# When partial sums that GpSimd makes are added up in a state-space scan

## The chip, the cores and the metric

The kernel runs on one core of one Trainium2 chip. A core has five engines with a queue of instructions each: TensorE (PE in the rows; its weight loads are PEld) for matrix products, VectorE (DVE), ScalarE (ACT), GpSimd (POOL) and SyncE (SP), which issues transfers between memory and the core. Each queue is worked off in order, and engines wait for each other by semaphores. TensorE, VectorE and ScalarE share an accumulator memory, PSUM; GpSimd works on the core's other memory, SBUF. The metric is the time of one execution on the device in microseconds; less is better.

## The reference

Two layers on 2 x 1024 tokens of 512 values. The change touches one part of the first: the selective scan of a Mamba block. For every channel (1024), every batch element (2) and every one of 16 states it runs a recurrence over the 1024 tokens, weighs it with C and sums over the states:

```python
def step(state, inp):
    u, dlt, Bs, Cs = inp
    dA = jnp.exp(dlt.reshape(b, NC, DPG)[..., None] * A_g)
    du = (dlt * u).reshape(b, NC, DPG)
    state = dA * state + du[..., None] * Bs[:, :, None, :]
    y = jnp.einsum('bgdn,bgn->bgd', state, Cs).reshape(b, D_INNER)
    return (state, y)
...
y = y + x.transpose(0, 2, 1) * D_param
y = y * jax.nn.silu(z)
```

Before it stand a normalisation, the input projection, a short convolution and the step sizes; behind it the output projection, a feed-forward layer on selected tokens, causal attention and a mixture of experts. None of these is changed.

## The kernel before

The kernel is written engine by engine, with every wait written out. The stages follow each other: `project_in`, `selective_scan`, `mix_out`, then ranking, feed-forward, attention, experts and the final combination. A barrier and a freeing of semaphores lie between stages.

`selective_scan` works in 16 **rounds**: 8 tiles of 128 channels by 2 batch elements (c, b in the code, g = 2c + b). A round has 16 **slots**, one for each state n. A tile is 128 channels x 1024 tokens. For each state:

- ScalarE makes `decay` = exp(delta * a) in PSUM (line 608; two buffers).
- GpSimd makes `inp` = du * B, with B spread over the partitions by a transfer (line 635; four buffers).
- VectorE runs the recurrence `h` along the tokens in one instruction (line 659; four buffers).
- TensorE **spreads** C over the partitions into `ps_c` with two matmuls against a 0/1 matrix (line 711). There is one `ps_c`, so spread n + 1 waits until product n has read it.
- The product of `h` with C: for twelve states VectorE makes it straight from `ps_c` (`hc`, line 687; four buffers). For states 3, 7, 11 and 15 (`ON_POOL`) ScalarE first copies `ps_c` to `c_sb` (line 595) and GpSimd makes the product (`hcp`, line 627; two buffers).
- TensorE **adds** the product to `ps_y` with matmuls against the identity (line 723; the profile has four records for each addition, two for each half of the tokens). `ps_y` is one accumulator for the round: state 0 starts it, state 15 ends it.

After the last addition VectorE **finishes** the round: line 667 adds u * D into `ps_y`, line 671 multiplies by the gate. The finish of a round stands on VectorE behind the product of state 1 of the next. TensorE may start the next sum (addition 0) only after that, which is the wait for `fin_ok` in slot 1.

TensorE's order is what matters here. In slot n it issues spread n + 1 and then one addition; which, the list `ADDED` says: states 0, 1, 2 in slots 1 to 3, each one slot late, then in slots 4 to 6 the states 4, 5, 6, in slot 7 state 3, in slots 8 to 10 their own states, in slot 11 state 7, and so on; slot 15 has state 11, and state 15 is added in slot 0 of the next round. So each slot has one spread and one addition behind it, and the products of states 3, 7 and 11 are added four slots after their own. `added` gives VectorE and GpSimd the place of a state in that list: the count of `sum_ok` from which a buffer of `hc` or `hcp` may be written again.

The orders of the other engines that touch this: VectorE has recurrence n + 1 ahead of product n. ScalarE copies `ps_c` of a GpSimd state n behind the `decay` of state n + 2. GpSimd makes product n behind `inp` of state n + 3.

Of the kernel before, what the change touches and what calls it, by code (L numbers as in the profile page):

```python
# [461 lines left out]
def selective_scan(nc, a, w_out):  # L462
# [8 lines left out]
    N = D_STATE  # L471
    ON_POOL = (3, 7, 11, 15)
    ON_DVE = [n for n in range(N) if n not in ON_POOL]
    ND, NP, RP = len(ON_DVE), len(ON_POOL), 2
    ADDED = [0, 1, 2]
    for n in range(4, N):
        ADDED.append(n - 4 if n in ON_POOL else n)
    ADDED.append(N - 1)


    def done_dve(m):
        return sum(1 for n in ON_DVE if n <= m) if m >= 0 else -sum(1 for n in ON_DVE if n > m + N)

    def done_pool(m):
        return sum(1 for n in ON_POOL if n <= m) if m >= 0 else -sum(1 for n in ON_POOL if n > m + N)

    def added(g, n, back):
        return Z + g * N + (0 if back else N) + ADDED.index(n) + 1
    with Scope(nc, "scan") as s:
# [37 lines left out]
        def over_groups(eng, group):  # L527

            group(0, 0, None, (0, 1))
            with eng.Fori(0, NC_T - 1) as c:  # L530
                group(c, 1, (c, 0), (c + 1, 0))
                group(c + 1, 0, (c, 1), (c + 1, 1))
            group(NC_T - 1, 1, (NC_T - 1, 0), None)
# [161 lines left out]
        @block.tensor  # L695
        def _(pe):
            nc.tensor.nop().then_inc(sum_ok, N)
            pe.wait_ge(consts, Z + 4 * 16)
            pe.wait_ge(sel_ok, Z + 1)

            def spread(c, b, n):

                if n == 0:
                    pe.wait_ge(g_in[b], Z + (c + 1) * G_LOADS * 16)
                g = c * B + b
                if (n - 1) % N in ON_POOL:
                    pe.wait_ge(c_copied, Z + g * NP + done_pool(n - 1))
                else:
                    pe.wait_ge(hc_ok, Z + g * ND + done_dve(n - 1) + NH_)
                for half in range(L // 512):  # L710
                    last = nc.tensor.matmul(ps_c[:, half * 512:half * 512 + 512], sel[:, n % 4, :],  # L711
                                            cs[:, b, n // 4, half * 512:half * 512 + 512], start=True, stop=True)
                last.then_inc(c_full, 1)

            def add_up(g, n):
                if n in ON_POOL:
                    pe.wait_ge(hcp_ok, Z + g * NP + done_pool(n) + RP)
                    part = hcp[:, ON_POOL.index(n) % RP, :]
                else:
                    pe.wait_ge(hc_ok, Z + g * ND + done_dve(n) + NH_)  # L720
                    part = hc[:, ON_DVE.index(n) % R, :]
                for half in range(L // 512):
                    last = nc.tensor.matmul(ps_y[:, half * 512:half * 512 + 512], ident[:, :],  # L723
                                            part[:, half * 512:half * 512 + 512], start=(n == 0), stop=(n == N - 1))
                last.then_inc(sum_ok, 1)

            def group(c, b, before, after):
                g = c * B + b
                if not before:
                    spread(c, b, 0)  # L730

                for n in range(N):
                    if n + 1 < N:
                        spread(c, b, n + 1)
                    elif after:
                        spread(*after, 0)
                    if n == 0 and before:
                        add_up(g - 1, N - 1)
                    if n == 1:
                        pe.wait_ge(fin_ok, Z + g + FIN)  # L740
                    if n:
                        add_up(g, ADDED[n - 1])

            over_groups(pe, group)
            add_up(NC_T * B - 1, N - 1)

# [1772 lines left out]
def build(nc, a):  # L2519

    def weights(stack, name, k, n):
        return stack.enter_context(nc.sbuf_tensor(f"ahead_{name}", [P, k, n], F32))

    project_in(nc, a)
    with ExitStack() as st:
        w_out = weights(st, "w_out", NC_T, D)
        selective_scan(nc, a, w_out)
        mix_out(nc, a, w_out)
    with ExitStack() as st:
        w1_hi, w1_lo = weights(st, "w1_hi", KD, DF), weights(st, "w1_lo", KD, DF)  # L2530
        rank_tokens(nc, a, w1_hi, w1_lo)
        select_ffn(nc, a, w1_hi, w1_lo)
    attend_in(nc, a)
    with ExitStack() as st:
        w_o, wg, wu = (weights(st, n, KD, D) for n in ("w_o", "wg_s", "wu_s"))
        wd = weights(st, "wd_s", I_SH // P, D)
        attend(nc, a, ((w_o, "w_o"), (wg, "wg_s"), (wu, "wu_s"), (wd, "wd_s")))
        attend_out(nc, a, w_o)
        shared_ffn(nc, a, wg, wu, wd)
    route_tokens(nc, a)  # L2540
    experts(nc, a)
    combine(nc, a)
# [81 lines left out]
```

## Time and profile before

| what | us |
|---|---|
| median of 3 runs (lowest 2942.16, highest 2944.88) | 2944.18 |
| profiled execution | 2944.88 |
| its span, first to last instruction | 2943.2 |
| TensorE busy in the span | 2277.0 |
| VectorE busy | 1769.1 |
| GpSimd busy | 1114.3 |
| ScalarE busy | 1064.5 |

No engine is busy throughout, because the stages have different limits; the scan, some 824 us of the span, has its own. A row of a timeline gives start, duration, engine, line, operation, result <- operands with shapes, how many instructions were merged, and in brackets for how long the engine was idle before and what ended that. Rows of windows give the busy time of each engine in a stretch, the share of TensorE's clock that was granted (PEclk: 1.00 is the full clock) and the use of the DMA engines. Matmuls are pipelined: a row's duration reaches to the result of its last matmul, and the next may start before that.

### The profile page before, as it was taken

The page shows a single profiled execution, that of the slowest core. Times are in us where ns is not written, and L with a number is a line of the kernel's source. Part 1 is how long each engine was busy: PE and PEld are TensorE (multiplying, and loading weights), DVE is VectorE, ACT ScalarE, POOL GpSimd, SP SyncE. Part 2 cuts the span into 40 slices and gives each one's busy share as a digit, 9 for nine tenths or more (in the row PEclk, how much of TensorE's full clock was granted, in tenths as well). Part 3 has the DMA queues.
Part 4 walks back from the last instruction along what each step waited for, and adds up shares of the span by engine and source line. Part 5 has one row for each costly group of instructions (what it writes and reads, how often), then busy time and mean ns, then how long its engine had stood idle before and what let it go on. Part 6 is the DMA issues. An engine that isn't in the chain of part 4 may idle for free. (4 is left out here: it accounts for less than half of the span.)

```text
span 2943.2 us, 32229 instructions
## 1 busy us (share of the span) xinstructions
PE 2277.0 (77%) x9729; PEld 1344.6 (46%) x9729; DVE 1769.1 (60%) x2277; ACT 1064.5 (36%) x1515; POOL 1114.3 (38%) x614
## 2 busy tenths in 40 slices
PE   7999847777777777590799497899997697089991
PEld 3444312222222222280555375454545576079991
DVE  4778769999999999666000442566754321234443
ACT  4444434444444444311210210355553211056660
POOL 1112368998989898404000201000000221423335
PEclk9999979999999999895899698699998799589996
DMA  3444386868678685546200445444525320478876
GB/s 142 162 161 161 124 281 197 252 212 262 216 236 244 204 263 194 191 144 241 94 29 11 162 186 203 131 155 148 188 73 182 127 73 32 174 264 278 280 264 250
DMA packets 245272, 528.91 MB, mean 180 GB/s; under 512 B 22724, under 2 KB 77140, under 8 KB 244532
## 3 DMA queue, kind: packets, MB, share of 16 engines
q1 hardware_dynamic: 233028, 486.23, 49.6%
q0 software_dynamic: 12144, 41.43, 3.7%
q8 instruction: 53, 0.87, 0.1%
q14 instruction: 47, 0.39, 0.0%
HBM read 367.75 MB, written 159.57 MB: 179 GB/s over the span
## 5 line engine op out<-in xcount | busy, mean ns | idle before, releaser
L635 POOL TENSOR_TENSOR scan_inp<-scan_du,scan_b_bc 128x1024 f32<-128x1024 f32 x256 | 594.1, 2352 | 54.4 <-DMA scan_b_bc<-s_b 51.5
L659 DVE TENSOR_TENSOR_SCAN scan_h<-scan_decay,scan_inp 128x1024 f32<-128x1024 f32 x256 | 576.8, 2272 | 36.6 <-POOL scan_inp L635 36.2
L608 ACT ACTIVATE scan_decay<-scan_delta,scan_a_cur 128x1024 f32<-128x1024 f32 x256 | 286.2, 1118 | 406.5 <-DVE scan_h L659 403.0
L723 PE MATMUL scan_ps_y<-scan_hc,scan_ident 128*128 128x512 f32 x768 | 385.3, 626 | 27.9 <-DVE scan_y L671 27.9
L711 PE MATMUL scan_ps_c<-scan_cs,scan_sel 96*128 96x512 bf16 x512 | 160.2, 395 | 213.2 <-DVE scan_hc L687 180.6
L1607 ACT ACTIVATE att_p<-att_ps_s 128x512 f32<-128x512 f32 (+3 forms) x384 | 172.9, 491 | 174.8 <-PE att_ps_s L1528 112.0
L687 DVE TENSOR_TENSOR scan_hc<-scan_h,scan_ps_c 128x1024 f32<-128x1024 f32 x192 | 228.3, 1189 | 1.5 <-PE scan_ps_c L711 1.5
L711 PEld LDWEIGHTS scan_ps_c<-scan_cs,scan_sel 96*128 96x128 bf16 x512 | 35.4, 99 | 417.4 <-DVE scan_hc L687 345.3
L723 PEld LDWEIGHTS scan_ps_y<-scan_hc,scan_ident 128*128 128x128 f32 x768 | 151.1, 199 | 162.0 <-issue 102.3
L2413 DVE TENSOR_TENSOR moe_wgu_lo<-moe_wgu,moe_wgu_hi 128x1024 fp32r<-128x1024 f32 x62 | 73.2, 1222 | 208.6 <-ACT moe_wgu_hi L2338 208.6
L627 POOL TENSOR_TENSOR scan_hcp<-scan_h,scan_c_sb 128x1024 f32<-128x1024 f32 x64 | 150.5, 2352 | 76.7 <-DVE scan_h L659 44.8
L1634 DVE CUSTOM_DVE_ANT_0 att_junk<-att_ps_a,att_mask 128x128 f32<-128x128 f32 (+3 forms) x256 | 120.3, 486 | 90.9 <-PE att_ps_a L1505 90.5
L1505 PE MATMUL att_ps_a<-att_kT,att_q 96*128 96x512 f32 (+3 forms) x384 | 149.8, 430 | 26.4 <-DMA att_kT<-s_k 21.9
L1525 PE MATMUL att_ps_s<-att_q,att_kT 98*128 98x512 f32 (+3 forms) x384 | 145.0, 400 | 7.7 <-DMA att_q<-att_shift_rows 4.5
L2397 POOL TENSOR_TENSOR moe_wd_lo<-moe_wd,moe_wd_hi 128x1024 fp32r<-128x1024 f32 x31 | 74.4, 2401 | 198.7 <-ACT moe_wd_hi L2359 198.7
L273 PE MATMUL proj_ps_a<-proj_xnT,proj_w_in 128*128 128x512 f32 x320 | 140.7, 599 | 2.9 <-ACT proj_z L371 2.1
L273 PE MATMUL proj_ps_v<-proj_xnT,proj_w_in 128*128 128x512 f32 x288 | 129.2, 598 | 9.7 <-DVE proj_c_res L432 9.7
L1109 DVE TENSOR_TENSOR ffn_y<-ffn_ps_y,ffn_b 128x512 f32<-128x512 f32 x8 | 5.5, 692 | 199.9 <-PE ffn_ps_y L1076 199.9
L244 POOL CAST proj_c_mid<-proj_c_res 128x512 bf16<-128x512 f32 x32 | 21.7, 679 | 267.7 <-DVE proj_c_res L432 267.7
L723 PE MATMUL scan_ps_y<-scan_hcp,scan_ident 128*128 128x512 f32 x256 | 120.6, 592 | 0.6 <-POOL scan_hcp L627 0.6
L1480 POOL DMA_DIRECT2D s_xs<-att_zeros x30 | 21.7, 734 | 252.1 <-DVE att_oT L1664 252.1
L1632 DVE TENSOR_REDUCE att_top<-att_ps_a 128x1 f32<-128x512 f32 x128 | 88.0, 688 | 39.5 <-PE att_ps_a L1505 38.4
(304 smaller groups left out, 4870.4 us busy)
## 6 DMA issues: line engine op xcount, KB each, us to landing
scan_b_bc<-s_b SPq DMA_DIRECT2D x256, 512.0 KB, 10.2
s_xs<-att_zeros POOLq DMA_DIRECT2D x31, 512.0 KB, 7.3
moe_xs<-s_xs SPq DMA_DIRECT2D x31, 512.0 KB, 5.4
moe_wgu<-in_wg SPq DMA_DIRECT2D x31, 512.0 KB, 3.8
moe_wgu<-in_wu SPq DMA_DIRECT2D x31, 512.0 KB, 4.7
moe_wd<-in_wd SPq DMA_DIRECT2D x31, 512.0 KB, 4.8
s_ys<-moe_y SPq DMA_DIRECT2D x31, 512.0 KB, 5.2
scan_cs<-s_c SPq DMA_DIRECT2D x48, 256.0 KB, 15.1
```

What stands on the lines that cost most here:

```text
L273: last = nc.tensor.matmul(dst, w_in[:, k, m * P:(m + 1) * P], xnT[:, ch, k, :], start=(k == 0), stop=(k == KD - 1))
L608: nc.scalar.activation(decay[:, n % RD, :], delta[:, b, :], ACT.Exp, scale=a_cur[:, b, n:n + 1]).then_inc(exp_ok, 1)
L627: nc.gpsimd.tensor_tensor(hcp[:, j % RP, :], h[:, n % NH_, :], c_sb[:, j % RP, :], ALU.mult).then_inc(hcp_ok, 1)
L635: nc.gpsimd.tensor_tensor(inp[:, n % R, :], du[:, b, :], b_bc[:, k, :], ALU.mult).then_inc(inp_ok, 1)
L659: nc.vector.tensor_tensor_scan(h[:, n % NH_, :], decay[:, n % RD, :], inp[:, n % R, :], 0.0, ALU.mult, ALU.add).then_inc(scan_ok, 1)
L687: nc.vector.tensor_tensor(hc[:, j % R, :], h[:, n % NH_, :], ps_c[:, :], ALU.mult).then_inc(hc_ok, 1)
L711: last = nc.tensor.matmul(ps_c[:, half * 512:half * 512 + 512], sel[:, n % 4, :], cs[:, b, n // 4, half * 512:half * 512 + 512], start=Tru ...
L723: last = nc.tensor.matmul(ps_y[:, half * 512:half * 512 + 512], ident[:, :], part[:, half * 512:half * 512 + 512], start=(n == 0), stop=(n ...
L1505: nc.tensor.matmul(ps_a[:, bank(g, ring(j)), 0:n], q[0:K_ROWS, n_buf, h, t * P:(t + 1) * P].bitcast(F32R), kT[0:K_ROWS, n_buf, h, k:k + n] ...
L1525: last = nc.tensor.matmul(ps_s[:, k % NS, lo:hi], kT[:, b, h, kb * P:(kb + 1) * P].bitcast(F32R), q[:, b, h, half * CH + lo:half * CH + hi ...
L1607: nc.scalar.activation(p[:, step % 2, h, lo:hi], ps_s[:, k % NS, lo:hi], ACT.Exp, scale=SCALE).then_inc(exp_ok, 1)
L1634: nc.vector.tensor_tensor_reduce(junk[:, j % NA, 0:n], src, mask[:, CH - n:CH], 1.0, -HIGH, ALU.add, ALU.max, dst).then_inc(top_ok, 1)
```

## The change

The list `ADDED`, and TensorE's loop in the same order: an addition of a VectorE state now stands in that state's own slot (state 0 in slot 1, ahead of state 1), and an addition of a GpSimd state in the slot after its own, behind that slot's addition.

```diff
-    ADDED = [0, 1, 2]
-    for n in range(4, N):
-        ADDED.append(n - 4 if n in ON_POOL else n)
+    ADDED = [0]
+    for n in range(1, N):
+        if n not in ON_POOL:
+            ADDED.append(n)
+        if n - 1 in ON_POOL:
+            ADDED.append(n - 1)
     ADDED.append(N - 1)
...
                     if n == 1:
                         pe.wait_ge(fin_ok, Z + g + FIN)
-                    if n:
-                        add_up(g, ADDED[n - 1])
+                        add_up(g, 0)
+                    if n and n not in ON_POOL:
+                        add_up(g, n)
+                    if n - 1 in ON_POOL:
+                        add_up(g, n - 1)
```

The list was 0, 1, 2, 4, 5, 6, 3, 8, 9, 10, 7, 12, 13, 14, 11, 15 and becomes 0, 1, 2, 4, 3, 5, 6, 8, 7, 9, 10, 12, 11, 13, 14, 15. Slots 3, 7, 11 and 15 have no addition any more; slots 1, 4, 8 and 12 have two. The other engines keep their instructions and their order; line numbers behind the list grow by 3.

TensorE at the start of a round, before: spread 1, addition of state 15 of the round before (scan_hcp), spread 2, the wait for the finish (its register at L740), addition 0, spread 3, addition 1, spread 4. Each row has both halves of the tokens; ISA and REGISTER_ALU rows set the values of waits.

```order
L711 MATMUL scan_ps_c<-scan_cs,scan_sel 128x512 x2
L717 ISA
L723 MATMUL scan_ps_y<-scan_hcp,scan_ident 128x512 x2
L709 REGISTER_ALU
L711 MATMUL scan_ps_c<-scan_cs,scan_sel 128x512 x2
L740 REGISTER_ALU
L723 MATMUL scan_ps_y<-scan_hc,scan_ident 128x512 x2
L709 REGISTER_ALU
L711 MATMUL scan_ps_c<-scan_cs,scan_sel 128x512 x2
L723 MATMUL scan_ps_y<-scan_hc,scan_ident 128x512 x2
L707 ISA
L711 MATMUL scan_ps_c<-scan_cs,scan_sel 128x512 x2
```

The same place in the changed kernel, from spread 1 to spread 4:

```order
L714 MATMUL scan_ps_c<-scan_cs,scan_sel 128x512 x2
L720 ISA
L726 MATMUL scan_ps_y<-scan_hcp,scan_ident 128x512 x2
L712 REGISTER_ALU
L714 MATMUL scan_ps_c<-scan_cs,scan_sel 128x512 x2
L743 REGISTER_ALU
L726 MATMUL scan_ps_y<-scan_hc,scan_ident 128x512 x4
L712 REGISTER_ALU
L714 MATMUL scan_ps_c<-scan_cs,scan_sel 128x512 x2
L726 MATMUL scan_ps_y<-scan_hc,scan_ident 128x512 x2
L710 ISA
L714 MATMUL scan_ps_c<-scan_cs,scan_sel 128x512 x2
```

Additions 0 and 1 have become one row of four matmuls ahead of spread 3, and addition 2 stands ahead of spread 4.

TensorE in the middle of a round, before: spread 7, addition 6, spread 8, addition 3 (scan_hcp), spread 9, addition 8, spread 10.

```order
L711 MATMUL scan_ps_c<-scan_cs,scan_sel 128x512 x2
L723 MATMUL scan_ps_y<-scan_hc,scan_ident 128x512 x2
L707 REGISTER_ALU
L711 MATMUL scan_ps_c<-scan_cs,scan_sel 128x512 x2
L717 REGISTER_ALU
L723 MATMUL scan_ps_y<-scan_hcp,scan_ident 128x512 x2
L709 REGISTER_ALU
L711 MATMUL scan_ps_c<-scan_cs,scan_sel 128x512 x2
L723 MATMUL scan_ps_y<-scan_hc,scan_ident 128x512 x2
L709 REGISTER_ALU
L711 MATMUL scan_ps_c<-scan_cs,scan_sel 128x512 x2
```

The changed kernel from spread 7 to spread 10:

```order
L714 MATMUL scan_ps_c<-scan_cs,scan_sel 128x512 x2
L726 MATMUL scan_ps_y<-scan_hc,scan_ident 128x512 x2
L710 REGISTER_ALU
L714 MATMUL scan_ps_c<-scan_cs,scan_sel 128x512 x2
L712 REGISTER_ALU
L714 MATMUL scan_ps_c<-scan_cs,scan_sel 128x512 x2
L726 MATMUL scan_ps_y<-scan_hc,scan_ident 128x512 x2
L720 REGISTER_ALU
L726 MATMUL scan_ps_y<-scan_hcp,scan_ident 128x512 x2
L712 REGISTER_ALU
L714 MATMUL scan_ps_c<-scan_cs,scan_sel 128x512 x2
```

Spreads 8 and 9 follow each other with no addition between, and the addition of GpSimd's product (now that of state 7) stands behind addition 8, ahead of spread 10.

## Rows read from the trace of the kernel before

**Rows 1.** The page's costliest groups: count, then busy us, mean ns, idle before.

```profile
L659 DVE TENSOR_TENSOR_SCAN scan_h<-scan_decay,scan_inp 128x1024 f32<-128x1024 f32 x256 | 576.8, 2272 | 36.6 <-POOL scan_inp L635 36.2
L687 DVE TENSOR_TENSOR scan_hc<-scan_h,scan_ps_c 128x1024 f32<-128x1024 f32 x192 | 228.3, 1189 | 1.5 <-PE scan_ps_c L711 1.5
```

**Rows 2.** Windows, all engines in order PE, PEld, DVE, ACT, POOL, then PEclk.

```profile
448.00:1205.00 757.00, 568.14 (x1424) 216.97 (x1423) 754.91 (x446) 328.62 (x325) 687.70 (x297) 0.96 0.73 227
```

**Rows 3.** VectorE's waits in the same stretch: total us, times, longest.

```profile
DVE scan_hc L687 <- PE scan_ps_c L711: 1.5, 2, 0.8
```

**Rows 4.** VectorE's timeline around one start of a round.

```profile
607.08 1.27 DVE L667 SCALAR_TENSOR_TENSOR scan_ps_y<-scan_u,scan_d_cur,scan_ps_y 128x1024 f32<-128x1024 f32 x1
...
617.22 1.19 DVE L687 TENSOR_TENSOR scan_hc<-scan_h,scan_ps_c 128x1024 f32<-128x1024 f32 x1
...
629.34 1.19 DVE L687 TENSOR_TENSOR scan_hc<-scan_h,scan_ps_c 128x1024 f32<-128x1024 f32 x1
...
635.97 1.19 DVE L687 TENSOR_TENSOR scan_hc<-scan_h,scan_ps_c 128x1024 f32<-128x1024 f32 x1
```

**Rows 5.** TensorE's timeline over the same stretch.

```profile
600.57 0.60 PE L711 MATMUL scan_ps_c<-scan_cs,scan_sel 96*128 96x512 bf16 x2
...
603.90 0.61 PE L711 MATMUL scan_ps_c<-scan_cs,scan_sel 96*128 96x512 bf16 x2 [1.02 <-DVE scan_hc L687]
604.35 1.88 PE L723 MATMUL scan_ps_y<-scan_hcp,scan_ident 128*128 128x512 f32 x4
607.22 0.60 PE L711 MATMUL scan_ps_c<-scan_cs,scan_sel 96*128 96x512 bf16 x2 [0.99 <-DVE scan_hc L687]
609.67 3.39 PE L723 MATMUL scan_ps_y<-scan_hc,scan_ident 128*128 128x512 f32 x4 [1.85 <-DVE scan_y L671]
612.98 0.61 PE L711 MATMUL scan_ps_c<-scan_cs,scan_sel 96*128 96x512 bf16 x2
613.42 1.88 PE L723 MATMUL scan_ps_y<-scan_hc,scan_ident 128*128 128x512 f32 x4
615.14 0.60 PE L711 MATMUL scan_ps_c<-scan_cs,scan_sel 96*128 96x512 bf16 x2
...
627.26 0.60 PE L711 MATMUL scan_ps_c<-scan_cs,scan_sel 96*128 96x512 bf16 x2
627.69 1.88 PE L723 MATMUL scan_ps_y<-scan_hcp,scan_ident 128*128 128x512 f32 x4
630.59 0.60 PE L711 MATMUL scan_ps_c<-scan_cs,scan_sel 96*128 96x512 bf16 x2 [1.02 <-DVE scan_hc L687]
...
633.90 0.60 PE L711 MATMUL scan_ps_c<-scan_cs,scan_sel 96*128 96x512 bf16 x2 [0.99 <-DVE scan_hc L687]
```

**Rows 6.** ScalarE's timeline: its copy of ps_c for state 3.

```profile
613.70 1.01 ACT L595 COPY scan_c_sb<-scan_ps_c 128x1024 f32<-128x1024 f32 x1 [0.74 <-PE scan_ps_c L711]
```

**Rows 7.** GpSimd's timeline: its products of states 3 and 7.

```profile
615.21 2.35 POOL L627 TENSOR_TENSOR scan_hcp<-scan_h,scan_c_sb 128x1024 f32<-128x1024 f32 x1 [2.99 <-DVE scan_h L659]
...
627.32 2.35 POOL L627 TENSOR_TENSOR scan_hcp<-scan_h,scan_c_sb 128x1024 f32<-128x1024 f32 x1 [0.51 <-DVE scan_h L659]
```

**Rows 8.** TensorE's windows around finishes, and one between: PE busy, PEclk, DMA.

```profile
452.80:467.80 15.00, 9.82 (x26) 1.00 0.64 194
...
605.60:620.60 15.00, 11.14 (x26) 0.89 0.62 199
620.60:656.50 35.90, 26.92 (x72) 1.00 0.83 246
...
911.10:926.10 15.00, 11.55 (x24) 0.77 0.65 184
```

**Rows 9.** TensorE's windows: two stretches at the low clock.

```profile
609.15:612.55 3.40, 2.88 (x4) 0.50 0.53 181
1069.94:1076.76 6.82, 6.24 (x10) 0.50 0.96 305
```

**Rows 10.** VectorE's timeline: a product of state 4 behind the longer low stretch.

```profile
1077.21 1.22 DVE L687 TENSOR_TENSOR scan_hc<-scan_h,scan_ps_c 128x1024 f32<-128x1024 f32 x1 [0.74 <-PE scan_ps_c L711]
```

## The prediction

> **What bounds the kernel now.** The change lies in the scan stage alone, so I read that stage and not the page's totals. First the costliest groups: VectorE's recurrence takes 576.8 us in 256 instructions and its product with C another 228.3 us in 192 [rows 1]. Then the engines' busy time in a stretch of nearly fifteen rounds: of 757 us VectorE works 754.91 and GpSimd 687.70; TensorE has 568.14 [rows 2]. Then VectorE's waits over those rounds: 1.5 us for ps_c, in two places, and nothing else [rows 3]. So in the scan every microsecond by which VectorE is made late is a microsecond of the kernel, and no edit to TensorE's order can give back more than that 1.5 us, as VectorE's own instructions do not change. The question is only whether the new order makes VectorE wait.
>
> VectorE needs three things of TensorE: ps_c for each product (L687), the finished sum in ps_y for the finish (L667), and, through ScalarE's copy of ps_c and GpSimd's product, the slots of states 3, 7, 11 and 15. I take the timelines of one round boundary from there: VectorE [rows 4], TensorE [rows 5], ScalarE's copy [rows 6], GpSimd's products [rows 7]. TensorE is idle in pieces of at most 1.02 us, apart from the finish of a round, where it has 0.99 us, a spread of 0.60, and 1.85 us of waiting for VectorE's L671 [rows 5].
>
> The clock comes last. In rows of 15 us around each of the 15 finishes the granted clock is 0.89 or 0.77 in thirteen (ten and three) and 1.00 in two, and 1.00 in all that lies between [rows 8]. Full is 2.4 GHz, and a low stretch stands at 0.50, which is 1.2 GHz; it is 3.4 us long at 609 us, 6.8 us at 1070 [rows 9]. So 2.84 us of idling within 3.44 us cost TensorE its clock 13 times in 15, and idling by 1 us at a time, with 2.3 us of matmuls between, never did.
>
> **The change part by part.** No instruction is added or dropped. ps_y gets the same 16 additions a round, in another order, and the thresholds that VectorE and GpSimd wait for follow the list. An addition (four matmul records) takes 1.72 us at full clock (613.42 to 615.14) and 3.31 at the low one (609.67 to 612.98); a spread takes 0.44 from start to start [rows 5].
>
> The waits at the moved additions cost nothing by themselves. The addition of state 7 now stands behind spread 9 and the addition of 8. GpSimd's product 7 is ready at 627.32 + 2.35 = 629.67 [rows 7], and TensorE comes to it at 630.59 + 0.44 + 1.72 = 632.75: 3.1 us to spare. Product 3 (615.21 + 2.35 = 617.56) has as much. hc and hcp slots come free earlier or at the same time as before, which is worth nothing to an engine that does not wait for them.
>
> (A) Behind states 3, 7 and 11 of every round (3 x 16 = 48 places). The slot after spread 8 loses its addition, and slot 8 has two. First the pair at full clock: spread 9 at 630.59, additions to 630.59 + 0.44 + 2 x 1.72 = 634.47, then spread 10, done 0.60 later at 635.07; it was issued at 633.90 before [rows 5]. VectorE takes that ps_c at 635.97 [rows 4]. Slack 0.9 us, so nothing is lost. But the emptied slot leaves TensorE without work from 627.26 + 0.60 = 627.86 to 630.59: 2.73 us unbroken, where it had 1.02. That is nearly the 2.84 us of the finish, after which the clock fell in 13 of 15. If a low stretch of 3.4 us begins as the pair does, half its work is lost, 1.7 us, and the product is 1.7 - 0.9 = 0.8 us late; if it begins 1.6 us or more before the pair, less than the slack is lost and nothing shows. So 0 to 0.8 us a place. I take the middle, 0.4: 48 x 0.4 = 19 us.
>
> (B) Start of a round, 15 places. Additions 0 and 1 now both stand behind the wait for the finish, ahead of spread 3. With the first at low clock and the second at full, as in the rows, spread 3 moves from 612.98 to 614.70, ScalarE's copy from 613.70 to 615.42 and its end to 616.43 [rows 6]. Spread 4 comes behind addition 2 at 614.70 + 0.44 + 1.72 = 616.86 and ends at 617.46; VectorE wanted it at 617.22 [rows 4]: 0.25 us late, or about 4 us in all. Where the clock stays low longer, the row of 1077.21 shows what that is worth already now: VectorE waits 0.74 us there for spread 4 [rows 10], and the second addition at the low clock adds up to 1.6. So 0.25 to 2 us; nearer to the rows of the common case I take 0.5: 15 x 0.5 = 7.5 us.
>
> (C) End of a round, 15 places. Slot 15 loses the addition of state 11, so TensorE idles from 600.57 + 0.60 = 601.17 to 603.90, again 2.73 us. Spread 1 and the addition of 15 follow at 603.90 and end at 606.23; VectorE's L667 wants the sum at 607.08 [rows 4, 5]: slack 0.85. Both at the low clock take 0.43 + 1.59 = 2.0 us more, 1.2 late. 0 to 1.2 us; middle 0.6: 15 x 0.6 = 9 us.
>
> Sum: 19 + 7.5 + 9 = 35 us. The profiled execution took 2944.88 us, 1.7 beside its span of 2943.2, and becomes 2980; the median of the runs stands 0.7 lower, so 2979 us. With every place at its lower end the sum is +4 (2948), with every place at its upper 38 + 30 + 18 = 86 (3030).
>
> Whether a pause of 2.73 us lowers the clock is the whole of it. The Trainium skill (TensorE: Matmul & The Clock Gate, "HAM oscillation — how this bites in real kernels") blames such clock loss on waits between short bursts of matmuls and advises to run matmuls together before the next wait so that the array stays warm. By that advice a pair of additions in one burst is the better shape, and the time would be that of the first rival, some 2948. The thirteen low rows at the finishes speak against it: what counts there is the pause that is left, and gathering work makes the pause longer.
>
> **Rivals.** (1) The pauses do not lower the clock, and the pairs hide in the 0.9 us of slack. For it: no pause but those of the finish ever lowered the clock in these rounds, and two finishes of 15 kept it. Against it: the new pause is as long as the idling of the finish and has no spread in its middle. Only (B) is left, at 0.25 us: 2948, which is not slower by the bound below. It holds if A's emptied slots show a clock of 1.00.
>
> (2) TensorE waits in line for GpSimd's product. An addition of state 7 that isn't ready now blocks spread 10 behind it, where it stood three slots further on before. For it: GpSimd is 687.70 of 757 us busy and starts its products only behind ScalarE's copy. Against it: 3.1 us to spare, of which (B) takes 1.7 at product 3. It decides once a product is 3.1 + 0.9 = 4 us late; with 1 us at each of the 48 places it gives 2945 + 48 = 2993.
>
> (3) The clock stays low through the rounds: a pair at low clock ends so late that the next pause comes before a rise, as 6.8 us at 1070 hints. Then most places pay their upper end, 3006 to 3030.
>
> (4) The earlier freed slots help. There is 1.5 us of VectorE's waiting to win [rows 3], so 2943: the same by the bound.
>
> **How the numbers follow.** What a measurement of this kernel can tell from no change is about 0.2%, 5.9 us. Forecast 0.72; rival 1 0.10, rival 2 0.06, rival 3 0.07, rival 4 0.05 (0.02 of it for something faster that I don't see, 0.03 for the same). So faster 0.02, same 0.13, slower 0.85. The range leaves out the cases without loss and the worst: low 2952 (a quarter of A and C and (B) at its least, 2944 + 8), high 3006 (seven tenths of the upper sum).
>
> **What would show it.** Each step has its mark in the profile after. Clock: the scan's mean granted clock falls from 0.96 [rows 2], and low stretches lie after states 3, 7, 11 and 15 and not only at the finish; if it stays at 0.96 and the time rises, A and C are wrong. VectorE: its wait for ps_c at L687 grows from 1.5 us to some 25, at the products of states 4, 6, 10 and 14, and L667 gets a wait for ps_y of some 9 us. GpSimd: no wait of TensorE's L726 for scan_hcp of more than a few microseconds; tens of them would be rival 2. Busy times of VectorE and GpSimd stay. All stages after the scan stay within a few microseconds; a difference that lies there would make the forecast wrong whatever the total says.

## The result: 53 us slower

The changed kernel takes 2997.3 us (median of 4 runs, 2990.6 to 3002.1) against 2944.5 for the kernel before in the same runs: a ratio of 1.0174, with a 95% interval of 1.0158 to 1.0191. The forecast was 2979 in a range of 2952 to 3006, slower. The way, the place and the mechanism came out; the sum was 18 us short: two of its three terms were too small and the third too large.

The page of the profile after, its costliest groups in the scan, which answer to [rows 1] (line numbers are 3 higher):

```profile
span 2995.6 us, 32257 instructions
...
L662 DVE TENSOR_TENSOR_SCAN scan_h<-scan_decay,scan_inp 128x1024 f32<-128x1024 f32 x256 | 577.5, 2276 | 36.4 <-POOL scan_inp L638 36.1
L726 PE MATMUL scan_ps_y<-scan_hc,scan_ident 128*128 128x512 f32 x768 | 444.5, 714 | 24.4 <-DVE scan_y L674 24.4
...
L690 DVE TENSOR_TENSOR scan_hc<-scan_h,scan_ps_c 128x1024 f32<-128x1024 f32 x192 | 230.4, 1200 | 48.1 <-PE scan_ps_c L714 48.1
```

VectorE's product waited 1.5 us for ps_c and now waits 48.1. That is the loss, read in one row. From the first recurrence to the last gate the scan grew from 823.8 to 877.7 us, by 53.9: 46.6 more of these waits, 1.5 more ahead of the finishes, and 5.9 in which VectorE counts as busier (1775.0 us against 1769.1). Some 3.0 of the 5.9 are longer instructions (a product that waited shows 1.22 us, another 1.19 or 1.20); the rest fits with overlap that is lost, as an instruction that had to wait no longer starts under the end of the one before it. All other stages together changed by -1.5 us, the rest of the span's 52.4.

Why TensorE is late stands in its windows. The columns are the stretch, TensorE's busy time, the granted clock, DMA share and GB/s. First nearly fifteen rounds, which answer to [rows 2]:

```profile
448.00:1255.00 807.00, 634.36 (x1429) 0.86 0.69 213
```

Then one round, cut where the clock changes:

```profile
998.96:1009.20 10.24, 8.54 (x12) 0.50 0.43 137
1009.20:1026.27 17.07, 12.50 (x35) 1.00 1.02 306
1026.27:1029.68 3.41, 3.41 (x6) 0.50 1.02 200
1029.68:1039.92 10.24, 7.65 (x22) 1.00 1.02 328
1039.92:1043.33 3.41, 3.41 (x5) 0.50 0.49 150
```

The mean granted clock in the scan fell from 0.96 to 0.86. In place of one stretch at 1.2 GHz a round there are three in most rounds: a long one around the finish, one behind the empty slot 7, one behind the empty slot 11. TensorE's timeline of that round, which answers to [rows 5]:

```profile
1003.47 6.52 PE L726 MATMUL scan_ps_y<-scan_hc,scan_ident 128*128 128x512 f32 x8 [1.54 <-DVE scan_y L674]
1009.83 0.60 PE L714 MATMUL scan_ps_c<-scan_cs,scan_sel 96*128 96x512 bf16 x2
1010.26 1.88 PE L726 MATMUL scan_ps_y<-scan_hc,scan_ident 128*128 128x512 f32 x4
1011.98 0.60 PE L714 MATMUL scan_ps_c<-scan_cs,scan_sel 96*128 96x512 bf16 x2
1013.98 0.60 PE L714 MATMUL scan_ps_c<-scan_cs,scan_sel 96*128 96x512 bf16 x2 [1.40 <-DVE scan_hc L690]
...
1026.10 0.92 PE L714 MATMUL scan_ps_c<-scan_cs,scan_sel 96*128 96x512 bf16 x2 [2.73 <-DVE scan_hc L690]
1026.81 3.30 PE L726 MATMUL scan_ps_y<-scan_hc,scan_ident 128*128 128x512 f32 x4
1029.95 1.88 PE L726 MATMUL scan_ps_y<-scan_hcp,scan_ident 128*128 128x512 f32 x4
1031.66 0.60 PE L714 MATMUL scan_ps_c<-scan_cs,scan_sel 96*128 96x512 bf16 x2
```

At 1026.10 stands the pause of 2.73 us that the emptied slot left, then spread 9, addition 8 at the low clock, addition 7 at the full one, and spread 10 only at 1031.66. At 1003.47 additions 0 and 1 run as one block of eight records, 6.52 us, all of it low. VectorE's timeline over the same stretch has what it cost:

```profile
1012.70 1.22 DVE L690 TENSOR_TENSOR scan_hc<-scan_h,scan_ps_c 128x1024 f32<-128x1024 f32 x1 [1.60 <-PE scan_ps_c L714]
...
1032.39 1.22 DVE L690 TENSOR_TENSOR scan_hc<-scan_h,scan_ps_c 128x1024 f32<-128x1024 f32 x1 [0.84 <-PE scan_ps_c L714]
...
1045.45 1.22 DVE L690 TENSOR_TENSOR scan_hc<-scan_h,scan_ps_c 128x1024 f32<-128x1024 f32 x1 [0.84 <-PE scan_ps_c L714]
```

Those are the products of states 4, 10 and 14. Counted so over all 16 rounds, state 4 waits 21.6 us (15 times), state 6 waits 0.8 (once), state 10 12.4 (15 times), state 14 13.3 (16 times): together the 48.1 of the page's row.

TensorE's wait for GpSimd's products, the second rival, is one wait in the whole scan:

```profile
PE scan_ps_y L726 <- POOL scan_hcp L630: 2.1, 1, 2.1
```

### The profile page after: what moved, and what is told of

Its sections match the earlier page's. It is cut to its first block and busy times, and to the rows that moved or that the text cites. A ratio compares the mean times of both kernels' runs of the same rounds, so it can differ in the third digit from the quotient of the medians.

```text
span 2995.6 us, 32257 instructions
## 1 busy us (share of the span) xinstructions
PE 2344.7 (78%) x9729; PEld 1381.5 (46%) x9729; DVE 1775.0 (59%) x2277; ACT 1061.9 (35%) x1515; POOL 1114.7 (37%) x614
## 5 line engine op out<-in xcount | busy, mean ns | idle before, releaser
L726 PE MATMUL scan_ps_y<-scan_hc,scan_ident 128*128 128x512 f32 x768 | 444.5, 714 | 24.4 <-DVE scan_y L674 24.4
L726 PEld LDWEIGHTS scan_ps_y<-scan_hc,scan_ident 128*128 128x128 f32 x768 | 172.9, 227 | 201.4 <-issue 140.4
L690 DVE TENSOR_TENSOR scan_hc<-scan_h,scan_ps_c 128x1024 f32<-128x1024 f32 x192 | 230.4, 1200 | 48.1 <-PE scan_ps_c L714 48.1
L714 PEld LDWEIGHTS scan_ps_c<-scan_cs,scan_sel 96*128 96x128 bf16 x512 | 42.6, 98 | 360.8 <-DVE scan_hc L690 255.8
L726 PE MATMUL scan_ps_y<-scan_hcp,scan_ident 128*128 128x512 f32 x256 | 137.5, 663 | 2.1 <-POOL scan_hcp L630 2.1
L1082 PE MATMUL ffn_ps_y<-ffn_w,ffn_hT 128*128 128x512 f32 x256 | 110.4, 593 | 1.6 <-ACT ffn_hT L1100 1.6
```

Source lines behind the costliest of these rows:

```text
L690: nc.vector.tensor_tensor(hc[:, j % R, :], h[:, n % NH_, :], ps_c[:, :], ALU.mult).then_inc(hc_ok, 1)
```

## The experiments

Two theories stood against each other. **Clock**: the emptied slots lower TensorE's clock, and a pair of additions is late only when the clock is low. **Order**: two additions in line ahead of a spread make that spread late at either clock, and the low clock stands beside it. Each ratio below is to the kernel before, run beside it.

### The empty slots filled

The changed order, with additions of zero where a slot has none. `zero` is the identity times 0, `sel32` a constant:

```diff
+            def add_zero():
+                for half in range(L // 512):
+                    nc.tensor.matmul(ps_y[:, half * 512:half * 512 + 512], zero[0:C_ROWS, :],
+                                     sel32[:, :, :].rearrange("r n p -> r (n p)"), start=False, stop=False)
...
                     if n - 1 in ON_POOL:
                         add_up(g, n - 1)
+                    if n in ON_POOL:
+                        add_zero()
```

> The changed kernel's order, with additions of zero (a zero matrix against a constant, of an addition's length) in the emptied slots 3, 7, 11 and 15. Theory 'clock' (the emptied slots lower the clock, and the pairs are late only at the low clock): the low stretches inside the rounds go, VectorE's waits at the products of states 10 and 14 (28 us in the changed kernel) go to about 0, and the wait of state 4 (23 us) falls to some 0.25 to 0.7 a round, 4 to 10 us; time 2950 to 2957. Rival 'order' (two additions in line ahead of a spread make it late at either clock): TensorE has still more to do, the waits of 10 and 14 stay at some 0.9 each, time 2995 or more.

2947.6 us, ratio 1.0016 (1.0003 to 1.0029). TensorE has more to do and the kernel is some 50 us faster than the changed one; it is even 2 us under what the clock theory gave. Its window over the scan, and then VectorE's only wait there (total us, times, longest):

```profile
448.00:1205.00 757.00, 652.95 (x1650) 0.96 0.73 227
```

```profile
DVE scan_hc L692 <- PE scan_ps_c L716: 4.9, 15, 1.7
```

TensorE is busy for 653 us of 757, against 568 before, at the clock of before; what is left of the wait is all at state 4. The order theory falls here: the pairs are all in place and cost nothing at states 10 and 14.

### The middle pairs alone, and the first pair alone

In the first of the two, states 0 to 2 stay as in the kernel before; in the second, only the start of the round is changed. Both take TensorE's loop from a list; the first `SLOTS` line below is that of the first kernel, the second that of the other:

```diff
-                    if n:
-                        add_up(g, ADDED[n - 1])
+                    for m in SLOTS[n]:
+                        add_up(g, m)
...
+    SLOTS = [[], [0], [1], [2], [4, 3], [5], [6], [], [8, 7], [9], [10], [], [12, 11], [13], [14], []]
...
+    SLOTS = [[], [0, 1], [2], [], [4], [5], [6], [3], [8], [9], [10], [7], [12], [13], [14], [11]]
```

> States 0, 1 and 2 are added as in the kernel before (slots 1 to 3, one slot late), so that slot 3 is not empty; the pairs in slots 4, 8 and 12 and the empty slots 7, 11 and 15 stay. Clock: the pair of slot 4 has no pause ahead of it and no wait at state 6; the pairs of 8 and 12 keep their 0.9 each, 28 us; the start of the round keeps a low clock from the empty slot 15 but only single additions, up to 0.7 a round, 0 to 11 us: 2973 to 2985. Order: the three pairs cost alike, with 0.9 at state 6 too, 3 x 16 x 0.9 = 43 us: 2988, and the start of the round nothing.

> Only the start of the round is changed: additions 0 and 1 in slot 1, 2 in slot 2, slot 3 empty; all else as in the kernel before. Clock: the low stretch at the start of a round is that of the finish again, not the one that the emptied slot 15 began, so state 4 waits 0.25 to 0.7 us a round and not 1.5: 4 to 10 us, 2949 to 2955. Order: the pair in slot 1 costs by itself what state 4 waits in the changed kernel, 23 us: 2967.

The middle pairs alone: 2976.9 us, ratio 1.0113 (1.0096 to 1.0130). The first pair alone: 2950.0 us, ratio 1.0016 (1.0000 to 1.0032). VectorE's waits from 448 to 1205 us, first of the middle pairs, then of the first pair:

```profile
DVE scan_hc L685 <- PE scan_ps_c L709: 18.3, 23, 0.8
DVE scan_ps_y L665 <- PE scan_ps_y L721: 7.5, 11, 1.1
```

```profile
DVE scan_hc L685 <- PE scan_ps_c L709: 3.1, 14, 0.4
```

The pair of slot 4 is there in the first kernel, with no pause ahead of it, and state 6 waits in no round; states 10 and 14 wait 10 and 14 times. So not the pair costs but the pair behind a pause.

The first kernel also holds a comparison in itself. TensorE pauses 2.73 us ahead of spread 9 in all 16 rounds, and behind this pause the clock falls in ten of them; product 10 waits in those ten and in no other. Here is spread 9, the pair, spread 10 and VectorE's product 10, first in a round without the fall, then in one with it:

```profile
746.02 0.61 PE L709 MATMUL scan_ps_c<-scan_cs,scan_sel 96*128 96x512 bf16 x2 [2.73 <-DVE scan_hc L685]
746.46 1.88 PE L721 MATMUL scan_ps_y<-scan_hc,scan_ident 128*128 128x512 f32 x4
748.18 1.88 PE L721 MATMUL scan_ps_y<-scan_hcp,scan_ident 128*128 128x512 f32 x4
749.89 0.60 PE L709 MATMUL scan_ps_c<-scan_cs,scan_sel 96*128 96x512 bf16 x2
751.39 1.19 DVE L685 TENSOR_TENSOR scan_hc<-scan_h,scan_ps_c 128x1024 f32<-128x1024 f32 x1
```

```profile
798.72 0.88 PE L709 MATMUL scan_ps_c<-scan_cs,scan_sel 96*128 96x512 bf16 x2 [2.73 <-DVE scan_hc L685]
799.40 3.34 PE L721 MATMUL scan_ps_y<-scan_hc,scan_ident 128*128 128x512 f32 x4
802.58 1.88 PE L721 MATMUL scan_ps_y<-scan_hcp,scan_ident 128*128 128x512 f32 x4
804.29 0.60 PE L709 MATMUL scan_ps_c<-scan_cs,scan_sel 96*128 96x512 bf16 x2
805.02 1.22 DVE L685 TENSOR_TENSOR scan_hc<-scan_h,scan_ps_c 128x1024 f32<-128x1024 f32 x1 [0.83 <-PE scan_ps_c L709]
```

Order, pair and pause are the same in both; only the clock differs. And a pause of 2.73 us does not lower the clock every time.

Both totals lie where the clock theory had them. They do not add up: 33 + 6 us (the 6 is 0 to 9 by its interval) against the 53 of the whole change.

### The pauses alone

The kernel before without the additions of states 3, 7 and 11: slots 7, 11 and 15 are empty and no slot has a pair. Those products are made, waited for and left out of the sum.

```diff
+                if n in ON_POOL[:-1]:
+                    nc.tensor.nop().then_inc(sum_ok, 1)
+                    return
                 for half in range(L // 512):
```

> The kernel before without the additions of states 3, 7 and 11 (their products are made and left out of the sum): slots 7, 11 and 15 are empty, and no slot has two additions. Clock: the clock falls in the rounds as in the changed kernel, but a spread and one addition at the low clock, 0.87 + 3.31 = 4.2 us, still leave the next spread ready at about 635.8 where VectorE wants it at 636.0, so little is lost: 2944 to 2952 with a scan clock well under 0.96. A rival 'low clock alone' (any low stretch makes VectorE late): 2965 or more. Rival 'order': 2944 and no statement on the clock.

2950.6 us, ratio 1.0016 (1.0003 to 1.0029). The scan's window, and then VectorE's waits in it:

```profile
448.00:1205.00 757.00, 541.06 (x1242) 0.88 0.73 227
```

```profile
DVE scan_ps_y L667 <- PE scan_ps_y L726: 5.1, 5, 1.3
DVE scan_hc L687 <- PE scan_ps_c L711: 0.8, 1, 0.8
```

The clock is as low as with the middle pairs (0.88; there too), and ps_c is late once. A low clock by itself costs next to nothing at the products here: a spread and a single addition, even at 1.2 GHz, leave the next spread in time. What is left is mostly the finish's wait, the mechanism of the prediction's term C.

### The middle pairs with their slots filled, and one slot later

The first kernel has the `SLOTS` of the middle pairs and fills their empty slots; the second moves each pair one slot on:

```diff
...
+                    if n in (7, 11, 15):
+                        add_zero()
```

```diff
-    SLOTS = [[], [0], [1], [2], [4, 3], [5], [6], [], [8, 7], [9], [10], [], [12, 11], [13], [14], []]
+    SLOTS = [[], [0], [1], [2], [4], [5, 3], [6], [], [8], [9, 7], [10], [], [12], [13, 11], [14], []]
```

> As the run with the middle pairs alone (2977 us), with additions of zero in the empty slots 7, 11 and 15: three pairs a round, no empty slot. Clock: the pairs run at the full clock and hide in their 0.9 us of slack, VectorE's waits at 10 and 14 (21 us in that run) and at the finish (9 us) go to 0: 2944 to 2947. Order: a pair is late whatever the clock, 2975 or more.

> As the run with the middle pairs alone (2977 us), but the products of states 3, 7 and 11 are added one slot later, in slots 5, 9 and 13: the same empty slots 7, 11 and 15, and the pair does not follow the pause at once. Clock: the clock falls as often, but under a single addition; the pair comes when it has mostly risen, and the spread behind it is that for ScalarE's copy or has its 0.9 us: waits at 10 and 14 mostly gone, the finish keeps its 9 us: 2950 to 2962. Order: a pair costs wherever it stands: 2975.

Filled: 2946.6 us, ratio 1.0009 (0.9997 to 1.0021), no different from the kernel before, with a wait for ps_c of 1.6 us and a granted clock of 0.95. One slot later: 2949.9 us, ratio 1.0013 (1.0002 to 1.0024). The scan's window of the later pairs, and then TensorE's timeline behind a pause:

```profile
448.00:1205.00 757.00, 587.60 (x1418) 0.92 0.74 227
```

```profile
1042.32 1.01 PE L709 MATMUL scan_ps_c<-scan_cs,scan_sel 96*128 96x512 bf16 x2 [2.18 <-DVE scan_hc L685]
1043.12 3.22 PE L721 MATMUL scan_ps_y<-scan_hc,scan_ident 128*128 128x512 f32 x4
1046.17 0.60 PE L709 MATMUL scan_ps_c<-scan_cs,scan_sel 96*128 96x512 bf16 x2
1046.61 1.88 PE L721 MATMUL scan_ps_y<-scan_hc,scan_ident 128*128 128x512 f32 x4
1048.32 1.88 PE L721 MATMUL scan_ps_y<-scan_hcp,scan_ident 128*128 128x512 f32 x4
```

The pause is there and the low clock too, but they meet a single addition; the pair comes at 1046.61, when the clock is back. The same pairs cost 33 us right behind the pause and 4 us one slot on. Two things differ between these runs, though: the later pairs also leave shorter pauses at the empty slots (2.18 us at most, not 2.73), and the clock falls less often (0.92 against 0.88). That the place matters is seen where it does fall: no product waits for ps_c in this kernel, in any round.

### Slot 15 alone filled

State 4 had waited three times what the prediction gave it. The first idea was that the emptied slot 15 starts the long low stretch.

```diff
+                    if n in (15,):
+                        add_zero()
```

> The changed kernel with additions of zero in slot 15 alone. If the emptied slot 15 is what makes the low stretch at the start of a round long (10.2 us in the changed kernel) and so the wait at state 4 three times what the prediction took, that wait falls from 22.6 us to the 7 us of the run with all slots filled, and the finish waits for nothing; the waits at 10 and 14 (28 us) stay: 2944 + 35 = 2979. If the pair in slot 1 makes it long by itself, the wait at state 4 stays above 15 us: 2990 or more.

3000.9 us, ratio 1.0172 (1.0144 to 1.0200), and state 4 waits 26.9 us, not less than before: the idea was wrong. The start of a round in this kernel, as the window of its low stretch and as TensorE's row of additions 0 and 1:

```profile
1005.58:1012.41 6.83, 5.93 (x7) 0.50 0.68 205
```

```profile
1006.48 6.61 PE L728 MATMUL scan_ps_y<-scan_hc,scan_ident 128*128 128x512 f32 x8 [1.85 <-DVE scan_y L676]
```

The same two in the kernel with the first pair alone:

```profile
1024.75:1028.16 3.41, 2.98 (x4) 0.51 0.52 190
```

```profile
1025.18 5.18 PE L721 MATMUL scan_ps_y<-scan_hc,scan_ident 128*128 128x512 f32 x8 [1.85 <-DVE scan_y L669]
```

With slot 15 filled the low stretch is no longer 10.2 us but 6.8, and still covers both additions. It begins 0.9 us ahead of the additions; with the first pair alone it begins 0.4 to 0.5 ahead and lasts 3.4. So the wait at state 4 goes with where in the round the fall comes and how long it lasts. The rounds take 54.6 us here and 51.2 there; that this sets the place of the fall is a guess, not shown. The pause at 15 is not needed for it.

### More work on VectorE

In the changed kernel ten of fifteen rounds take 54.66 to 54.76 us, with the waits at the same places. That suggested that the round settles on a length, and the waits only fill it up; then VectorE could work more at no cost.

```diff
+                    if n == N - 2:
+                        nc.vector.tensor_tensor(junk[:, :, :], sel32[:, :, :], sel32[:, :, :], ALU.subtract)
```

> The changed kernel with one more VectorE instruction a round behind product 14 (a subtraction of 96 x 512 values that nothing reads, some 0.69 us as other subtractions of that width, less some 0.1 of overlap: 0.6 x 16 = 10 us). Theory 'settled' (the round takes the length at which the low stretch lies at the same place of every round, 54.6 us; the waits are what fills it up): rounds stay at 54.6, VectorE's wait for ps_c shrinks by as much as it works more, 0 to +2 us against the changed kernel. Rival 'fixed' (each place has its price): waits stay, +10 us.

> Control: the same instruction in the kernel before, where VectorE has no wait to give up. Both theories: rounds grow from 50.92 to about 51.5, the time by 10 us to 2954.

> The changed kernel again, on the same chip as the two runs with the added instruction, as the base for them: 2990 to 3002 as in its runs so far, rounds of 54.6 us in most of the scan.

In the changed kernel 3017.8 us, in the kernel before 2988.3 us, and the changed kernel again 2998.0 us. The control (the kernel before with the same instruction) is far off its 2954, so the pair tells nothing on the question; the added instruction was not what it was taken for (in the control; minimum, median and maximum in ns):

```profile
L694 DVE TENSOR_TENSOR scan_junk<-scan_sel x16: 674/2316/2334, 443.4 to 1254.9; 96x512 f32<-96x512 f32 x16
```

The second try is half a product, read from PSUM as the products are:

```diff
+                    if n == N - 3:
+                        nc.vector.tensor_tensor(junk[:, :], h[:, n % NH_, :L // 2], ps_c[:, :L // 2], ALU.mult)
                     nc.vector.tensor_tensor(hc[:, j % R, :], h[:, n % NH_, :], ps_c[:, :], ALU.mult).then_inc(hc_ok, 1)
```

> The changed kernel with half a product more a round on VectorE ahead of product 13, read from ps_c like the products themselves and left unread (the subtraction of the last runs, with both sources outside PSUM, took 2.3 us and not 0.69): some 0.6 us x 16 = 10 us of work. Settled (the round takes the length at which the low stretch lies at the same place in every round): rounds stay near 54.6 to 54.7, the wait at state 4 falls from some 1.6 to 1.0 a round, the time stays within 3 us of the changed kernel's 2998. Fixed (each wait has its price): waits stay, 3008.

> Control: the same half product in the kernel before, where VectorE has 1.5 us of waiting to give up. Both: rounds 50.92 + 0.6 = 51.5, the time 2944 + 10 = 2954.

In the changed kernel 2997.7 us against 2998.0 without it, no difference; in the kernel before 2951.3 against 2944.2, so 7 us. The work looks free in the changed kernel, but these two times are each known to some 6 us only, so that a loss as large as the control's is not ruled out. If it is free, it is not for the reason that was to be tested: the wait at state 14, right behind the added instruction, fell from 13.3 to 3.7 us (in a profiled run of 3004.8 us) and took work up, while that at state 4 did not shrink (21.1 us; 17.4 in the profile of the changed kernel's second run). Why the rounds settle near 54.7 us stays open.

## Why the prediction held, and where its sizes were off

- **VectorE bounds the scan, nothing is to be won.** Right: each microsecond of the loss is VectorE's waiting or what the waiting undoes.
- **The waits for GpSimd's products cost nothing.** Right: one wait of 2.1 us.
- **A pause of 2.73 us lowers the clock, 13 finishes of 15 said so.** Right for this kernel: 0.86 for 0.96 in the scan, with the low stretches behind slots 7, 11 and around the finish. As a rule it is too strong: with the middle pairs alone the same pause lowered the clock in ten rounds of 16. This was the step on which all hung. Gathering two additions in a slot loses 53 us here, since the pause that gathering leaves is what the clock answers to, and the pair is what then runs at 1.2 GHz. With the gaps filled by useless matmuls, all the pairs cost 3 us and the middle ones 1. The advice that the prediction took from the Trainium skill (TensorE: Matmul & The Clock Gate, "HAM oscillation — how this bites in real kernels"), to run matmuls together ahead of the next wait, would have said 2948; this case does not bear it out.
- **A, the pairs of slots 4, 8 and 12: 19 us.** Measured 26.5 of waits (0.8 + 12.4 + 13.3). The price of a place was right at its upper end, 0.84 for 0.8, but I took the middle of 0 to 0.8 for all 48 places, as if the fall came anywhere. It came at the same place in nearly every round: 31 of 32 places behind slots 7 and 11 pay in full, one of 16 behind slot 3 pays. Slot 3's pause is only 1.40 us in nearly all rounds, as TensorE comes to it late from the start of the round; the prediction counted 2.73 for all. That the middle of 0.4 lies near the mean of 0.55 a place is luck: two places of three pay twice as much, the third next to nothing.
- **B, the start of the round: 7.5 us.** Measured 21.6, the largest miss. The step that failed is "the first at low clock and the second at full, as in the rows". With both low, additions 0 and 1 take 6.5 us instead of 5.0, and state 4 waits up to 1.9 us. The upper end of this term, 2 us a round (2.3 by its own two parts, 0.74 and 1.6), was in the text, with the 0.74 of [rows 10] as its mark; the choice of 0.5 was the error. Alone, with the pause of slot 3, this pair costs 6 us, close to what was forecast.
- **C, the end of the round: 9 us.** Measured 1.5. The clock does fall behind slot 15 (at 998.96 in the round shown, during addition 15), but mostly the sum still comes within the 0.85 us of slack. In the kernels with the middle pairs alone (7.5) or the pauses alone (5.1) the term is there. That it was put too high by 7.5 us hid a part of what A, B and the overlap lacked.
- **VectorE's busy time.** Some 6 us were not in the sum at all: the prediction had VectorE's busy time stay, and it grew by 5.9, about half of it in longer instructions.
- **Rival 3, a clock that stays low.** Its price came half true: at the start of the round and behind slots 7 and 11 nearly every place pays near its upper end. Its mechanism did not: between the low stretches the clock is back at 1.00, and the time stays under its 3006.
- **The low end of the range.** A quarter of A and C, 7 us, and (B) at its least, 4, make 11 and not the 8 in the text: 2955, not 2952. Nothing hangs on it here.

The terms were added up as if they were independent. They are not: beside the middle pairs the start of the round costs some 20 us (53 less 33), alone 6. Measured with it are longer rounds and a fall of the clock that comes earlier and lasts longer at their start; that the one causes the other is not shown.

## What to carry to other kernels

Before moving work on TensorE into fewer, longer bursts, look at what the clock does after the longest pause that the kernel has now; if it falls there, the move can buy a low clock for the burst behind it. Spare additions of zero or another useless matmul in the gap can be cheaper than the gap, and a pair placed one slot behind the first work after a pause cost little here. Where a loss depends on when in a loop something happens, do not take the middle for every pass without a reason. In the changed kernel nearly every round paid in full at the same places; with the middle pairs alone, every second round paid at state 10 for most of the scan, and there the middle would have been right.

## What was not expected of the hardware

A VectorE subtraction of 96 x 512 values with both sources in SBUF took 2.3 us in the middle of the rounds and 0.67 at its shortest, while half a product of 128 x 512 with one source in PSUM took 0.66 every time. GpSimd was at work beside a long one, as VectorE's and GpSimd's timelines of the kernel before with the added subtraction show:

```profile
710.64 2.33 DVE L694 TENSOR_TENSOR scan_junk<-scan_sel 96x512 f32<-96x512 f32 x1
```

```profile
703.13 9.30 POOL L636 TENSOR_TENSOR scan_inp<-scan_du,scan_b_bc 128x1024 f32<-128x1024 f32 x4
```

GpSimd's four instructions end at 712.43, half a microsecond ahead of the subtraction's end. The one that took 0.67 us stands in the last round, between two GpSimd instructions that lie 7.45 us apart:

```profile
1254.94 0.67 DVE L694 TENSOR_TENSOR scan_junk<-scan_sel 96x512 f32<-96x512 f32 x1
```

```profile
1247.30 2.35 POOL L636 TENSOR_TENSOR scan_inp<-scan_du,scan_b_bc 128x1024 f32<-128x1024 f32 x1
1257.10 2.34 POOL L628 TENSOR_TENSOR scan_hcp<-scan_h,scan_c_sb 128x1024 f32<-128x1024 f32 x1 [7.45 <-ACT scan_c_sb L596]
```

So a subtraction beside GpSimd ended half a microsecond after GpSimd's instruction: 2.33 us where GpSimd's went on for 1.79. In the changed kernel one took 1.91 us where it went on for 1.36. The Trainium skill (GPSIMD Engine Reference, 1. Specifications) says that GpSimd's way into SBUF is shared with VectorE and that VectorE instructions with two SBUF inputs contend for it; the numbers agree. The recurrence and the products of this kernel each read one operand from PSUM, and stay at 2.3 and 1.2 us beside a busy GpSimd.
